# Splitting whole 2048-column blocks in place, one instruction per part, in a three-sweep graph kernel

### What is the reference?

```python
h = relu(layernorm(x))
e = ...                                   # small products of h with W_u, W_i
x = x + layernorm(adj @ (adj.T @ e)) * gamma + beta + h
h = relu(layernorm(x))                    # T0
T1 = adj @ T0
out = T0 @ weight[0] + T1 @ weight[1]
T2 = 2.0 * (adj @ T1) - T0
out = out + T2 @ weight[2]
T3 = 2.0 * (adj @ T2) - T1
out = out + T3 @ weight[3]
x = x + out + bias
```

### Which lines change?

`hi_b` and `lo_b` are called once per block, on 2048 columns. The high part goes to one of four whole-block buffers, in the memory that the high and low half-block buffers had. The low part is written over the block itself in the ring slot. A ring slot is therefore free for the next load when TensorE has used it (`b_used`), not when its low part is made (`b_lo`). TensorE waits once per block for its low part, and counts `b_used` per block. ScalarE's copies at row ends come one block later in its order (`b - 4` and `b - 6` in place of `b - 2` and `b - 4`).

```diff
-HR = 4
+HB = 4
...
-        hiB = at("hiB", HI0 - 4096, [P, HR, 2, RB], F32R)
-        loB = at("loB", LO0, [P, HR, 2, RB], F32R)
+        hiB = at("hiB", HI0 - 4096, [P, HB, TB, RB], F32R)
+        loB = at("loB", RING0, [P, RING, TB, RB], F32R)
...
             for n in range(NB, len(CHUNKS)):
-                sp.wait_ge(b_lo, 2 * (n - RING) + 2)
+                sp.wait_ge(b_used, n - RING + 1)
                 load_b(n)
...
-            def hi_b(b):
-                n, h = divmod(b, 2)
+            def hi_b(n):
                 slot = (RING - 1 + n) % RING
-                if h == 0:
-                    act.wait_ge(blk_in[slot], 16 * (n // RING + 1))
-                if b >= HR:
-                    act.wait_ge(b_used, b - HR + 1)
-                elif b < HR - 1:
+                act.wait_ge(blk_in[slot], 16 * (n // RING + 1))
+                if n >= HB:
+                    act.wait_ge(b_used, n - HB + 1)
+                elif n < HB - 1:
                     act.wait_ge(strip_used, NU_A)
                 else:
                     act.wait_ge(h_row, NB)
-                a.activation(hiB[:, (b + 1) % HR, :, :], blkT[:, slot, 2 * h:2 * h + 2, :], ACT.Copy).then_inc(b_hi, 1)
+                a.activation(hiB[:, (n + 1) % HB, :, :], blkT[:, slot, :, :], ACT.Copy).then_inc(b_hi, 1)
 
             def row_ends(b):
-                if b - 2 in X_CLOSES:
+                if b - 4 in X_CLOSES:
...
-                if b - 2 in CLOSES:
-                    q = CLOSES[b - 2]
-                    n = (b - 2) // 2
-                    act.wait_ge(b_used, b - 1)
+                if b - 4 in CLOSES:
+                    q = CLOSES[b - 4]
+                    n = (b - 4) // 2
+                    act.wait_ge(b_used, n + 1)
...
-                if b - 4 in CLOSES:
-                    q = CLOSES[b - 4]
+                if b - 6 in CLOSES:
+                    q = CLOSES[b - 6]
...
-                if 0 <= b < NP:
-                    hi_b(b)
+                if 0 <= b < NP and b % 2 == 0:
+                    hi_b(b // 2)
...
-            def lo_b(b):
-                n, h = divmod(b, 2)
+            def lo_b(n):
                 slot = (RING - 1 + n) % RING
-                dve.wait_ge(b_hi, b + 1)
-                if b >= HR:
-                    dve.wait_ge(b_used, b - HR + 1)
-                else:
-                    dve.wait_ge(strip_used, NU_A)
-                v.tensor_tensor(loB[:, b % HR, :, :], blkT[:, slot, 2 * h:2 * h + 2, :], f32(hiB[:, (b + 1) % HR, :, :]),
+                dve.wait_ge(b_hi, n + 1)
+                v.tensor_tensor(loB[:, slot, :, :], blkT[:, slot, :, :], f32(hiB[:, (n + 1) % HB, :, :]),
                                 ALU.subtract).then_inc(b_lo, 1)
...
-                if 0 <= b < NP:
-                    lo_b(b)
+                if 0 <= b < NP and b % 2 == 0:
+                    lo_b(b // 2)
...
-                pe.wait_ge(b_lo, b + 1)
+                    pe.wait_ge(b_lo, n + 1)
                 bank = BANK[n]
+                slot = (RING - 1 + n) % RING
                 for kk in range(2):
                     k = 2 * h + kk
                     t = TB * j + k
-                    hi, lo = hiB[:, (b + 1) % HR, kk, :], loB[:, b % HR, kk, :]
+                    hi, lo = hiB[:, (n + 1) % HB, k, :], loB[:, slot, k, :]
...
-                last.then_inc(b_used, 1)
+                if h == 1:
+                    last.then_inc(b_used, 1)
```

More of the change, by code:

```diff
@@ L68 @@
 ZERO_ORDER = [7, 6, 5, 8, 9, 4, 3, 2, 1, 0]
-ZERO_PAIR = {}
+ZERO_USE = {}
 CLOSES, X_CLOSES, JOB_OF, BANK, BANK_AFTER = {}, {}, {}, {}, {}
@@ L81, in plan @@
         if kind in "XY" and r == NB - 1:
-            ZERO_PAIR[j] = 2 * n + 2
+            ZERO_USE[j] = n + 1
         if last and kind == "X":
@@ L159, in build @@
         LO0 = HI0 + HA * 4096
-        SP0 = LO0 + HR * 4096
+        SP0 = LO0 + 16384
         assert SP0 + 3328 + arena_base <= SBUF_END
@@ L413, in zero @@
             def zero(r):
-                pool.wait_ge(b_used, ZERO_PAIR[r])
+                pool.wait_ge(b_used, ZERO_USE[r])
                 pool.wait_ge(pair_ready, NB if r == NB - 1 else NB - 1)
@@ L533, in hi_b @@
                     act.wait_ge(h_row, NB)
-                a.activation(hiB[:, (b + 1) % HR, :, :], blkT[:, slot, 2 * h:2 * h + 2, :], ACT.Copy).then_inc(b_hi, 1)
+                a.activation(hiB[:, (n + 1) % HB, :, :], blkT[:, slot, :, :], ACT.Copy).then_inc(b_hi, 1)
             def row_ends(b):
-                if b - 2 in X_CLOSES:
-                    r = X_CLOSES[b - 2]
-                    n = (b - 2) // 2
-                    act.wait_ge(b_used, b - 1)
+                if b - 4 in X_CLOSES:
+                    r = X_CLOSES[b - 4]
+                    n = (b - 4) // 2
+                    act.wait_ge(b_used, n + 1)
                     act.wait_ge(fin_ready, JOB_OF["B", r])
                     a.activation(accX[:, :], accs[:, BANK[n], :], ACT.Copy).then_inc(x_copied, 1)
-                if b - 2 in CLOSES:
-                    q = CLOSES[b - 2]
-                    n = (b - 2) // 2
-                    act.wait_ge(b_used, b - 1)
+                if b - 4 in CLOSES:
+                    q = CLOSES[b - 4]
+                    n = (b - 4) // 2
+                    act.wait_ge(b_used, n + 1)
                     if q:
```

### What did one profiled run look like?

The page is one execution under the profiler, slowest core; times in us unless marked ns, Lnnn a source line. Parts: engine busy times, 40 slices in busy tenths (PEclk is TensorE's granted clock), DMA queues, the critical chain, the costliest instruction groups (busy, mean ns, idle before and its releaser), DMA issues.

```text
span 1367.8 us, 20999 instructions
## 1 busy us (share of the span) xinstructions
PE 1282.5 (94%) x8313; PEld 1096.2 (80%) x8313; DVE 882.0 (64%) x918; ACT 881.2 (64%) x976; POOL 113.0 (8%) x125
## 2 busy tenths in 40 slices
PE   5999999999999999999966889999999999999998
PEld 4999999999999999999845566777777877777666
DVE  4114444444444444444458988888887878999997
ACT  2355656565656566665635777777766667778886
POOL 2000000000000000000065221111111200000000
PEclk9999999999999999999966799999999999999999
DMA  5599999999999999999644799988898888999993
GB/s 171 207 417 378 322 318 320 322 323 330 318 322 321 323 322 320 320 328 324 244 188 154 280 391 347 363 340 338 340 339 324 293 339 328 383 403 412 398 421 146
DMA packets 106196, 436.84 MB, mean 319 GB/s; under 512 B 14669, under 2 KB 14709, under 8 KB 66165
## 3 DMA queue, kind: packets, MB, share of 16 engines
q1 hardware_dynamic: 105360, 434.45, 87.7%
q0 software_dynamic: 384, 1.05, 0.2%
q10 hardware_dynamic: 356, 0.02, 0.0%
HBM read 328.01 MB, written 107.48 MB: 318 GB/s over the span
## 4 chain that ended last, share of the span: by engine, by line
PE 78%; DVE 8%; issue 6%; ACT 4%; POOL 2%; SPq 1%; DMA 0%; DVEq 0%; POOLq 0%; ACTq 0%
PE t_acc L792 20%; PE psT L790 14%; PE acc L807 7%; PE accs L886 6%; PE acc L808 6%; PE accs L889 6%; DVE loB L717 6%; PE accs L891 5%; PE accs L890 5%; PE accs L887 5%; ACT hiB L534 3%; PE fin L911 1%; POOL loA L385 1%; PE fin L918 1%; PE t_acc L841 1%
## 5 line engine op out<-in xcount | busy, mean ns | idle before, releaser
L717 DVE TENSOR_TENSOR loB<-blkT,hiB 128x1024 fp32r<-128x1024 f32 x420 | 503.1, 1256 | 66.0 <-ACT hiB L534 63.7
L792 PEld LDWEIGHTS t_acc<-evec,nat 128*128 128x128 f32 x3200 | 465.1, 196 | 16.1
L792 PE MATMUL t_acc<-evec,nat 128*128 128x64 f32 x3200 | 470.7, 250 | 0.0
L644 DVE TENSOR_TENSOR loA<-aT,hiA 128x1024 fp32r<-128x1024 f32 x190 | 235.9, 1242 | 347.2 <-ACT hiA L472 347.2
L534 ACT ACTIVATE hiB<-blkT 128x1024 fp32r<-128x1024 f32 x420 | 423.8, 1055 | 49.7 <-PE accs L891 30.5
L790 PE MATMUL psT<-ident,nat 128*128 128x128 f32 x1600 | 448.5, 280 | 0.0
L465 ACT ACTIVATE aT<-psT 128x1024 f32<-128x1024 f32 x200 | 205.0, 1026 | 256.4 <-PE psT L790 256.4
L790 PEld LDWEIGHTS psT<-ident,nat 128*128 128x128 f32 x1600 | 308.3, 193 | 8.6
L886 PE MATMUL accs<-hiB,vw 128*128 128x512 f32 x440 | 195.6, 444 | 25.3 <-DVE loB L717 24.7
L472 ACT ACTIVATE hiA<-aT 128x1024 fp32r<-128x1024 f32 x200 | 209.4, 1048 | 2.7 <-PE acc L808 2.7
L807 PE MATMUL acc<-hiA,tT 128*128 128x512 f32 x400 | 180.4, 451 | 25.8 <-POOL loA L385 21.9
(11 more groups left out here) (101 smaller groups left out, 641.8 us busy)
## 6 DMA issues: line engine op xcount, KB each, us to landing
blkT<-scr SPq DMA_DIRECT2D x210, 1024.0 KB, 6.8
nat<-in_adj SPq DMA_DIRECT2D x100, 1024.0 KB, 9.4
scr<-aT SPq DMA_DIRECT2D x100, 1024.0 KB, 11.0
xin<-in_x SPq DMA_DIRECT2D x5, 256.0 KB, 5.3
pscr<-xin SPq DMA_DIRECT2D x1, 1280.0 KB, 13.0
part<-pscr SPq DMA_DIRECT2D x1, 1280.0 KB, 9.8
result<-outacc POOLq DMA_DIRECT2D x8, 128.0 KB, 6.0
result<-outacc SPq DMA_DIRECT2D x2, 128.0 KB, 2.0
```

The source lines that it names most:

```text
L644: v.tensor_tensor(loA[:, p % HA, :, :], aT[:, s % SLOTS, 2 * h:2 * h + 2, :], f32(hiA[:, p % HA, :, :]), ALU.subtract).then_inc(lo_ready, 1)
L717: v.tensor_tensor(loB[:, b % HR, :, :], blkT[:, slot, 2 * h:2 * h + 2, :], f32(hiB[:, (b + 1) % HR, :, :]), ALU.subtract).then_inc(b_lo, 1)
L792: last = mm(t_of[J % 2][:, k, :], nat[:, s % NAT, m, k * P:(k + 1) * P], evec[:, i * TB + m, :], start=i == 0 and k == 0 and m == 0, stop= ...
```

### How long did it take before?

| | before |
|---|---|
| time, median of three | 1369.8 us |
| the profiled execution | 1369.54 us, its span 1367.8 us |
| PE busy | 1282.5 us (94%) |
| DVE (VectorE) busy | 882.0 us (64%) |
| ACT (ScalarE) busy | 881.2 us (64%) |
| low parts of the sweeps, DVE L717, x420 | 503.1 us, 1256 ns each |
| high parts of the sweeps, ACT L534, x420 | 423.8 us, 1055 ns each |
| loads of turned blocks, x210 of 1 MB | 6.8 us from issue to landing (median) |

### Did it help?

New time over old: 1.0141, so slower.

The changed kernel takes 1389.6 us (median of four) against 1370.4 us for the kernel before beside it: a ratio of 1.0141, 95% interval 1.0123 to 1.0159. It is slower by 19 us, where 30 us less were forecast.

The account below looks back on a forecast made before the run. From about 763 us to the end VectorE and TensorE were taken to share the limit. Terms 8 + 5 + 18 + 4 - 5 = 30 us less gave 1340 us, 80% range 1318 to 1360.

Parts of the forecast that it names:

- VectorE's saving of 0.15 us per block: VectorE's two subtractions per block joined into one: 0.15 us less per block, about 16 us over 110 X and D blocks.
- 8 us over the X blocks: X blocks, said to run at VectorE's pace: cheaper subtractions shorten the kernel by 8 us.
- 5 us over the D blocks: D blocks, DMA engines already full: 5 us of an 8 us saving kept, as ten ring blocks are drawn down at the end.
- The later sweeps: Sweeps after the first: 5 us from cheaper subtractions over D blocks and the draining ring, 4 us from smaller row ends.
- 18 us back at row ends of the first sweep: Nine row ends of the first sweep: two of TensorE's supposed 5.5 us idle come back in each, 18 us.
- A lead of four blocks instead of two: High parts ahead of TensorE grow from two blocks to four; called the larger gain, behind the 18 us at row ends.
- Coarser filling, about 1 us at the start and at the last rows: Added cost of whole-block filling, about 1 us at the start and at the last rows, within the 5 us added.
- The strongest way to the other side: Ring slots released later starve loads: 0.3 us more per D block, no row-end gain, near 1380 us; slower overall given 0.06.

### Why was the prediction wrong?

The main cause: at two places in each row of the first sweep the engines that split the blocks stand in a row-end wait, and then TensorE has one or two blocks in hand. Behind VectorE's row-end adds the way to the next matmul is a low part; behind ScalarE's copy of the turned pair of T0 and T1 it is a high part and then a low part. With whole blocks these two take 1.92 + 2.30 = 4.2 us, with half blocks 1.06 + 1.24 = 2.3 us, and a block of two matmuls per 128 rows feeds TensorE for only 1.86 us. In the row shown, TensorE's gaps grew from 1.09 + 0.49 us to 2.15 at the first place and from 1.10 to 3.03 us at the second: 2.5 us more in a row, about 23 us in nine. Over the whole first sweep TensorE's idle time grew from 19.7 to 50.1 us, and the sweep by 30.2 us. With half-block instructions put back, and all else of the change kept, that idle time was 19.3 us and the kernel took 1351.4 us instead of 1389.6. The change is therefore two opposite ones: whole-block instructions as the row ends stand, 38 us more, and the rest (four whole-block buffers, writing in place, later row ends, later release of ring slots, not taken apart), 18 us less.

Point by point:

- **VectorE's saving of 0.15 us per block: right in size, not shown to shorten the path.** Measured 2 x 1256 - 2354 = 158 ns. Writing in place costs VectorE nothing that shows: 1251 ns per half block in place against 1256. The Trainium skill, "VectorE: DVE Perf Modes", section "The TRN2 errata — SBUF-src ops pay a fixed extra latency per instruction", says that an instruction with its source in SBUF pays a fixed extra cost per instruction rather than a factor, and gives (N + 151)/0.96 ns for a float32 tensor_tensor. By that, joining two of N = 1024 would save an estimated 157 ns; the trace agrees, with 158. That the saving shortens the kernel by 8 us over the X blocks and by 5 us over the D blocks, as the sum had it, no run shows: the fastest kernel is the one with half blocks, which does without it.
- **The later sweeps: a near number, not for the reason given.** The forecast gave 9 us there (5 us from cheaper subtractions over D blocks and the draining ring, 4 us for row ends), and they gained 10.4 us, with loads at 421 GB/s at their end as before. With half blocks put back, and so without the saving, they gained more, 14.6 us (289.1 us against 303.7). So the rest of the change makes the gain without the cheaper instructions, and that the two numbers are near each other is luck.
- **18 us back at row ends of the first sweep, by high parts further ahead: the step that failed.** The forecast said that TensorE "finishes its closing products at about 874.6 us and gets going again at 880.2", and took 5.5 us of idleness from that. The chain that ended last doesn't say so: between the two times it had left TensorE and followed the engine that released the matmul at 880.17. TensorE itself worked in between. In order of time, kernel before (in brackets the idle time):

```profile
874.15 0.39 PE L918 MATMUL fin<-w,pairT 128*128 128x64 f32 x2
874.35 0.48 PE L886 MATMUL accs<-hiB,vw 128*128 128x512 f32 x1
...
877.00 0.40 PE L887 MATMUL accs<-loB,vw 128*128 128x512 f32 x1
878.49 0.50 PE L886 MATMUL accs<-hiB,vw 128*128 128x512 f32 x1 [1.09 <-DVE loB L717]
...
880.17 0.50 PE L886 MATMUL accs<-hiB,vw 128*128 128x512 f32 x1 [0.49 <-DVE loB L717]
```

  There were 1.6 us to be won at this place in each row, not 5.5, of which two were to come back. And the deeper buffers won none of it: with half blocks put back and the four buffers kept, the gaps there were 1.08 and 0.48 us, and the first sweep was only 4.0 us shorter than before the change.
- **A lead of four blocks instead of two: not there when needed.** In the rows of time shown here ScalarE takes its instructions in the order of the program. Its copy of the turned pair stands behind the sixth high part after a row end, and TensorE turns the pair after the fifth block. However many buffers there are, ScalarE stands there until TensorE is one block behind it. The old buffers kept it near that anyway (12.6 us of waiting in the first sweep); the new ones let it come early and wait 56.7 us. ScalarE in order of time, kernel after:

```profile
888.03 5.52 ACT L532 ACTIVATE hiB<-blkT 128x2048 fp32r<-128x2048 f32 x3
900.34 0.60 ACT L563 ACTIVATE pairT<-ptr 128x512 f32<-128x512 f32 x1 [6.79 <-PE ptr L921]
900.83 3.70 ACT L532 ACTIVATE hiB<-blkT 128x2048 fp32r<-128x2048 f32 x2
```

  Three high parts, which fill the four buffers, then 6.79 us of standing still, though TensorE was through with the first of the four at about 895.6 us and with two more before 900.34. With only this copy moved two blocks later, and whole blocks kept, the kernel took 1355.4 us.
- **"Coarser filling, about 1 us at the start and at the last rows": mis-sized.** It is paid at every restart, twice in each of nine rows: 2.15 - 1.09 - 0.49 = 0.6 us behind the adds and 3.03 - 1.10 = 1.9 us behind the copy, in the row shown. And at the start it was not 1 us: the first row end came 4.4 us later (790.8 us against 786.4), and with half blocks put back at 785.8.
- **The strongest way to the other side, later release of ring slots: not what happened.** No wait of ScalarE for a load shows in the trace after, and the two kernels that keep this release, one with half blocks put back and one with the copy of the pair moved, took 1351.4 and 1355.4 us.

The two cures overlap: half blocks gave 38 us, the later copy of the pair 34 us. The first shortens the restarts, the second removes the worse one of each row. Whether both together give more was not run.

### What carries over to other kernels?

Before joining instructions to save their fixed cost, count the places where the pipeline restarts from empty: there the time of one instruction per stage counts, and a join of two nearly doubles it (here 1.24 to 2.30 us), while the saving (here 0.16 us per block) counts only where that engine sets the pace. A deeper buffer gives a lead only as far as the engine's program order lets it run: look for waits on the consumer that stand in the producer's order, and put them where the consumer has long passed. And take idleness from an engine's own row of time, not from a stretch in which the chain of waits leaves that engine.

### What did the runs show of the hardware that was not expected?

Behind its gap of 2.15 us in the changed kernel TensorE's matmuls started every 0.43 us between 893.3 and 896.7 us, then every 0.23 us again, that is at the lower and then the higher of its two clock levels. The granted clock was 0.51 from 893.3 to 896.7. Behind the longer gap of 3.03 us in the same row it was not: there the matmuls started every 0.23 us from the second on, at a granted clock of 1.00 from 905.2 to 915. The kernel before shows the same slow stretch, 0.50 from 880.7 to 884.0, behind gaps of only 1.09 and 0.49 us. So the length of the gap just before does not tell which restart is slow. The mean granted clock of the first sweep was 0.95 after, 0.97 before and 0.98 with half blocks. What the slow stretches cost is not shown: TensorE's busy time in the first sweep was 279.2 us after and 279.5 before. The Trainium skill, "TensorE: Matmul & The Clock Gate", Part 1, says that idleness throttles the engine and activity releases it; the trace agrees over the whole sweep, where idle time and low clock grew together, but not gap by gap.
